# Two transformer layers on eight cores: paired scores, centred last weights, spread expert rows, one written order per engine, and zero products in TensorE's waits

**Profiler page.** The page is one execution under the profiler, slowest core; times in us unless marked ns, Lnnn a source line. Parts: engine busy times, 40 slices in busy tenths (PEclk is TensorE's granted clock), DMA queues, the critical chain, the costliest instruction groups (busy, mean ns, idle before and its releaser), DMA issues.

```text
span 127.7 us, 2953 instructions; the slowest of 8 cores (124.4 to 127.7 us)
## 1 busy us (share of the span) xinstructions
PE 103.7 (81%) x1046; PEld 73.2 (57%) x1046; DVE 87.5 (69%) x301; ACT 63.4 (50%) x169; POOL 50.1 (39%) x126
## 2 busy tenths in 40 slices
PE   2939980996999989993999439869999985898991
PEld 3928860875886964591444115547697662466650
DVE  6736216658798899534376505898899879898772
ACT  4021210376668142900046831999997795454630
POOL 6109000467549696030025602360000447756620
PEclk9995999589999999999599955899999999559996
DMA  4799999999999811594029910000000000000013
GB/s 94 201 257 250 207 283 392 332 316 344 341 346 344 298 59 26 136 129 47 0 55 144 125 13 0 0 5 0 0 5 0 0 5 0 0 0 3 3 41 123
DMA packets 6780, 15.72 MB, mean 123 GB/s; under 512 B 927, under 2 KB 5102, under 8 KB 5742
## 3 DMA queue, kind: packets, MB, share of 16 engines
q1 hardware_dynamic: 6766, 15.54, 46.1%
HBM read 12.91 MB, written 0.52 MB: 105 GB/s over the span
## 4 chain that ended last, share of the span: by engine, by line
PE 38%; DMA 18%; DVE 12%; SPq 9%; ACT 8%; POOL 6%; issue 6%; POOLq 0%; DVEq 0%; ACTq 0%
DMA router<-in_router 9%; DMA chosen<-tern_in 9%; SPq L315 4%; PE bank_A L414 3%; PE bank_A L491 3%; PE bank_A L523 2%; PE bank_A L328 2%; SPq L295 2%; DVE arena L973 2%; PE bank_A L368 2%; ACT arena L777 2%; PE bank_A L634 2%; PE bank_A L591 2%; DVE asum L1050 2%; PE bank_B L491 1%
## 5 line engine op out<-in xcount | busy, mean ns | idle before, releaser
L328 PE MATMUL bank_A<-ident,arena 128*128 128x128 f32 x32 | 7.4, 322 | 1.1 <-DVE arena L973 0.9
L846 POOL TENSOR_SCALAR x_rms<-f_mv 128x1 f32<-128x1 f32 x4 | 1.2, 294 | 16.7 <-DVE f_mv L978 16.7
L523 PE MATMUL bank_A<-chosen,arena 128*32 128x256 f32 x32 | 3.9, 574 | 4.7 <-DMA chosen<-tern_in 4.7
L718 ACT ACTIVATE wvo_in<-bank_A 128x512 f32<-128x512 f32 x2 | 1.2, 600 | 12.3 <-PE bank_A L491 12.3
L846 POOL TENSOR_SCALAR o_rstd<-o_mv 128x1 f32<-128x1 f32 x4 | 1.2, 310 | 13.7 <-DVE o_mv L978 13.7
L328 PEld LDWEIGHTS bank_A<-ident,arena 128*128 128x128 f32 x32 | 3.8, 157 | 3.8 <-DVE arena L973 1.6
L338 PE MATMUL bank_B<-identb 128*128 128x128 bf16 x40 | 4.1, 297 | 2.2 <-POOL ident L833 2.2
L777 ACT ACTIVATE arena<-bank_B,factor 128x512 f32<-128x512 f32 x8 | 5.5, 688 | 0.5 <-PE bank_B L581 0.3
L1192 DVE TENSOR_REDUCE mx<-bank_A 128x4 f32<-128x512 f32 x8 | 5.5, 682 | 0.3 <-PE bank_A L556 0.2
L1192 DVE TENSOR_REDUCE mx<-bank_B 128x4 f32<-128x512 f32 x8 | 5.4, 681 | 0.1
L777 ACT ACTIVATE arena<-bank_A,factor 128x512 f32<-128x512 f32 x8 | 5.5, 686 | 0.0
(11 more groups left out here) (244 smaller groups left out, 353.0 us busy)
## 6 DMA issues: line engine op xcount, KB each, us to landing
w<-in_w SPq DMA_DIRECT2D x8, 1024.0 KB, 20.0
chosen<-wvo_in SPq DMA_DIRECT2D x8, 128.0 KB, 4.0
chosen<-tern_in SPq DMA_DIRECT2D x8, 128.0 KB, 5.2
tern_in<-in_tern SPq DMA_DIRECT2D x1, 768.0 KB, 10.0
b<-in_b SPq DMA_DIRECT2D x5, 128.0 KB, 8.7
x<-in_x SPq DMA_DIRECT2D x4, 128.0 KB, 8.2
ctx<-in_ctx SPq DMA_DIRECT2D x4, 128.0 KB, 8.1
wqk<-in_wqk SPq DMA_DIRECT2D x1, 512.0 KB, 4.2
```

The source lines that it names most:

```text
L328: mm = pe.transpose(bank[:, c * P:(c + 1) * P], t[:, c * P:(c + 1) * P], w.ident[:])
L523: mm = pe.matmul(A[t][G * n:G * n + G, 0:D], w.perm32[t][:, G * n:G * n + G], w.res[p][:, (t % TP) * NG + n, :], start=False, stop=True, s ...
```

**Starting point.**

| what | value |
|---|---|
| time, median of 2 runs | 128.49 us (128.16 to 128.82) |
| the profiled execution: its time, and the span of its slowest core | 129.49 us, 127.7 us |
| spans of the 8 cores | 124.4 to 127.7 us |
| mean granted TensorE clock of that core | 0.897 |
| busy share of the span: PE, DVE, ACT, POOL | 81%, 69%, 50%, 39% |
| chain that ended last: PE, DMA, DVE, SPq (SyncE's queue), ACT, POOL | 38%, 18%, 12%, 9%, 8%, 6% |
| DMA, 0 to 10 us, 10 to 20 us, 20 to 30 us | 191, 251, 350 GB/s |
| DMA, 55 to 60 us (only the experts' rows) | 92 GB/s, engines 83% busy |
| granted clock, 60 to 65, 70 to 80, 108 to 116 us | 0.66, 0.70, 0.57 |

**Reference program.**

```python
x = x + L0_xattn(ctx, ctx, layernorm(x), ...)   # one head: softmax(q k^T / 16) v, with Wq, Wk, Wv, Wo, biases
x = x + L0_ffn(layernorm(x), ...)
x = x + L1_xattn(layernorm(x), ctx, ...)
x = x + L1_ffn(layernorm(x), ...)

# L0_ffn: 128 experts (32 x 4 sets); in each group of 32 tokens an expert takes its best token
logits = einsum('bntd,des->bntes', grouped, Wc) + bc + tie
perm = (logits == max(logits, axis=-3))
inner = relu(einsum('bnesd,esdf->bnesf', einsum('bntd,bntes->bnesd', grouped, perm), W1) + b1)
result = einsum('bnesd,bntes->bntd', einsum('bnesf,esdf->bnesd', inner, W2) + b2, perm)

# L1_xattn: 16 query heads of 16, 8 key heads; every projection is a bit_linear
def bit_linear(x, w):            # rms_norm, then 8-bit rows, and weights of -1, 0, 1
    xq = act_quant(rms_norm(x)); wq = weight_quant(w)   # weight_quant divides by mean(|w|)
    return einsum('bni,oi->bno', xq, wq)
out = layernorm(softmax(q k^T / 4) v) * gamma + beta;  return bit_linear(out, wo)

# L1_ffn: base product plus one of four low-rank terms, picked per token by a small router
base = x @ W.T
logits = l2norm(x @ Wp.T + bp) @ l2norm(sim) * scale
ret = softmax(logits) at its argmax, 0 elsewhere
return base + sum_i ret_i * (x @ Wd_i.T) @ Wu_i.T
```

**Patch.**

- Every engine, SyncE's queue too, gets its own written order. The ternary weights and the router's are loaded ahead of the rows, b1 and wc; wqk and wvo come first, x and ctx after them. 'cols' goes out on ScalarE's queue, and the b1, wc and rows loads each have a semaphore.
- Scores and exponentials: the keys of even and odd pairs of heads lie on rows 0 to 63 and 64 to 127, without zero padding, and each product takes 64 rows; products on the upper and the lower rows alternate, into two banks.
- The expert results go to every eighth partition (q:ES:QUADS) where they went to 16 neighbours; the logits' weights, bias and b2 are permuted to match. Their second staging tile is a new one, no longer tern_in.
- The last layer's weights have their column means taken off (centre), so that x3 is transposed as it is, with no normalization ahead of it; the factor 1/std is applied after the products, to the router's sums and at the output.
- The quantization scale takes amax and 1/rms separately (inverse, scale, reach); a step of VectorE goes, and GpSimd gets one. The split of the maxima moves to GpSimd, and both halves of c_kT are one copy on ScalarE.
- TensorE multiplies zeros (w.idle) at the start (24 products of 256 columns for 40 of 128) and at 15 places (keep, 67 products in all) and once in scores1 of tile 0 (8 products).

```diff
-                sp.dma_start(w.res[p][q * each:(q + 1) * each], w.res_by_quad[b][:, q % 2 * D:(q % 2 + 1) * D]).then_inc(s.shuffled, 16)
+                sp.dma_start(w.res[p][q:ES:QUADS], w.res_by_quad[b][:, q % 2 * D:(q % 2 + 1) * D]).then_inc(s.shuffled, 16)
...
+SP_ORDER = """
+    wqk wvo x.0 x.1 ctx.0 ctx.1 tern router.0 x.2 ctx.2 rows b2 x.3 wc wd wu ctx.3 w2.0 b1.0 b1.1 b1.2 b1.3 w1.0 w1.1 w1.2 w1.3 w2.1 w2.2 w2.3
+"""
+PE_ORDER = """
+    keep.3.3 fold_qk keep.3.5 ctx_T.0 ctx_T.1 fold_vo keep.3.5 x_T.0 fold_bias keep.4.2 x_T.1 queries.0 queries.1 keep.6.4 tern_total values.0
...
+    heads_T.0 weighted.1 max_T.3 weights1.2 weights0.3 heads_T.1 weighted.2 weights1.3 heads_T.2 keep.0.4 weighted.3 keep.0.8 heads_T.3 keep.0.10
+    o_rounded_T.0 o_rounded_T.1 keep.3.3 o_project.0 o_project.1 o_rounded_T.2 x3_T.0 x3_T.1 o_project.2 joint.0 joint.1 keep.1.4 o_rounded_T.3 base.0
+    o_project.3 x3_T.2 x3_T.3 joint.2 joint.3 base.1 base.3 down_T.0 base.2 down_T.1 up.0 down_T.2 up.1 down_T.3 up.2 up.3
+"""
...
+    def spin(bank, count):
+        for _ in range(count):
+            pe.matmul(bank[:, 0:D], w.idle[:, 0:P], w.idle[:], start=True, stop=True)
+    def keep(unit):
+        bank, count = unit
+        spin((A + Bk)[bank], count)
...
+    def centre(_):
+        pe.wait_ge(s.small, 2)
+        pe.wait_ge(s.x1n, 1)
+        for c in range(DC):
+            mm = pe.matmul(Bk[0][:, 0:W_END], w.ones[:], w.wd[:, c, :], start=(c == 0), stop=(c == DC - 1))
+        mm.then_inc(s.small_ps, 1)
...
-            bank = (Bk, A)[n % 2][t]
-            for h in range(4 * (n % 2), 4 * (n % 2) + 4):
-                mm = pe.matmul(bank[:, (h % 4) * P:(h % 4 + 1) * P], w.qT[t][:, h, :], w.kT[t][:, n // 2, h // 2, :],
-                               start=True, stop=True)
-            mm.then_inc((s.msc0, s.msc1)[n % 2], 1)
+            for h in range(4):
+                for row, bank, done in ((0, Bk, s.msc0), (ROWS64, A, s.msc1)):
+                    mm = pe.matmul(bank[t][:, h * P:(h + 1) * P], w.qT[t][row:row + ROWS64, 4 * half + h, :],
+                                   w.kT[t][row:row + ROWS64, 2 * half + h // 2, :], start=True, stop=True)
...
+            for c in range(2):
+                for row, bank in ((0, A), (ROWS64, Bk)):
+                    pe.matmul(bank[t][:, c * 2 * P:(c + 1) * 2 * P], w.kT[t][row:row + ROWS64, 2 * half + c, :],
+                              w.qT[t][row:row + ROWS64, 4 * half + 2 * c:4 * half + 2 * c + 2, :].rearrange("p h t -> p (h t)"),
+                              start=True, stop=False, skip_group_check=True)
...
-        pe.wait_ge(s.dx, t + 1)
-        transposed(Bk[t], w.dx[t], s.dx_ps)
+        pe.wait_ge(s.x3, t + 1)
+        transposed(Bk[t], w.x[:, t, :], s.dx_ps)
...
-    def x3_norm(t):
-        normalize("d", t, w.dx[t], w.x[:, t, :], s.d_rstd, s.dx)
...
-        dve.tensor_tensor(w.out[t], A[t][:, 0:D], w.x[:, t, :], ALU.add).then_inc(s.out, 1)
+        dve.scalar_tensor_tensor(w.out[t], A[t][:, 0:D], w.rstd["d"][t][:], w.x[:, t, :], ALU.mult, ALU.add).then_inc(s.out, 1)
```

More of the change, by code:

```diff
@@ L42 @@
 C4 = KV // 2
+ROWS64 = P // 2
 PROJ = 64
@@ L52 @@
 QUANT_EPS = 1e-5
+TOP = 127.0
 NORM_EPS = 1e-12
@@ L71 @@
[L71 to L79, removed]
@@ L107 @@
[L107 to L117, removed]
@@ L123, in offsets, with sequence @@
+"""
+def sequence(text):
+    words = [word.split(".") for word in text.split()]
+    return [(name, tuple(map(int, unit)) if len(unit) == 2 else int(unit[0]) if unit else 0) for name, *unit in words]
+ORDERS = {"SP": sequence(SP_ORDER), "PE": sequence(PE_ORDER), "ACT": sequence(ACT_ORDER), "POOL": sequence(POOL_ORDER), "DVE": sequence(DVE_ORDER)}
 def offsets(widths):
@@ L137, with experts, slots @@
     pass
+def experts(t):
+    return t.rearrange("p (q j) -> p j q", q=QUADS)
+def slots(t):
+    return t.rearrange("p (j q) -> p j q", q=QUADS)
 def flat(t):
@@ L156 @@
 SEMAPHORES = """
[L157 to L163, removed]
+    idle ld_qk ld_vo ld_rows ld_tern ld_last res0 res1 shuffled out stored ident fold_ps bv_bc asum router_in small_ps small bo cT_ps xn cT
+    xT_ps xT folds qk_ps u_ps qk sc probs pT_ps probsT u att x1n x1T_ps x1T lg_ps permT pm_ps pbd hi lo gathered chosen hps by_token
+    hT_ps hbd rps c_y c_tps c8 tern kv klo vraw kt_ps perm32 scat y xq_ps x8 kT qp qlo2 qt_ps qT0 qT1 mx0 mx1 msc0 msc1 mxd mx_ps mxT
+    heads v1 exp0 exp1 esc0 esc1 pv oT o_ps o_y oq_ps oqT wo x3 dx_ps dxT fin dn dn_ps dnT up rec tern_scaled te nmax c_sq c_scale c_deq
+    khi blank scale deq qhi ob o_sq o_scale pj ssp rn d ex pool_step xb norm qlo x_mv x_rstd r_mv r_rstd c_rms f_mv rms o_mv o_rstd
+    o_rms d_mv d_rstd o_deq guarded vector_step order c_amax o_amax x_amax ld_cols ld_wc ld_b1
 """
@@ L241, in program @@
         w.hbd = wqk[:].rearrange("p (b n) -> p b n", b=EBLOCKS)
-        w.res_by_quad = [t[:, k * 2 * D:(k + 1) * 2 * D] for t in (wvo_in, tern_in) for k in range(BANKFULS // 2)]
+        w.res_by_quad = [t[:, k * 2 * D:(k + 1) * 2 * D] for t in (wvo_in, staged) for k in range(BANKFULS // 2)]
         w.A, w.Bk = ([ctx.enter_context(nc.psum_tensor(f"bank_{n}{t}", [P, 512], F32)) for t in range(T)] for n in "AB")
@@ L281, in transfers, with wqk, x, context @@
     x_in, c_in, out = (t.rearrange("(b t) d -> t b d", t=P) for t in (a.x, a.ctx, a.out))
-    def tile(t):
+    def wqk(_):
+        sp.dma_start(w.wqk[:], a.wqk).then_inc(s.ld_qk, 16)
+    def x(t):
         sp.dma_start(w.x[:, t, :], x_in[:, t, :]).then_inc(loads.x[t], 16)
+    def context(t):
         sp.dma_start(w.ctx[:, t, :], c_in[:, t, :]).then_inc(loads.ctx[t], 16)
-    tile(0)
-    sp.dma_start(w.wqk[:], a.wqk).then_inc(s.ld_qk, 16)
-    sp.dma_start(w.cols[:], a.cols).then_inc(s.ld_qk, 16)
@@ L290, in transfers @@
-    tile(1)
-    sp.dma_start(w.wvo_in[:], a.wvo).then_inc(s.ld_vo, 16)
-    sp.dma_start(w.rows[:], a.rows.partition_broadcast(P)).then_inc(s.ld_rows, 16)
-    sp.dma_start(w.wc[:], a.wc).then_inc(s.ld_rows, 16)
-    for n in range(QUAD):
-        sp.dma_start(w.b1[EB * PG * n:EB * PG * (n + 1)], a.b1[n].partition_broadcast(EB * PG)).then_inc(s.ld_rows, 16)
-    sp.dma_start(w.tern_in, a.tern).then_inc(s.ld_tern, 16)
-    sp.dma_start(w.router[:], a.router).then_inc(s.ld_tern, 16)
-    tile(2)
@@ L299, in transfers, with wvo, rows, wc @@
-    sp.dma_start(w.b2[:], a.b2).then_inc(s.ld_last, 16)
-    sp.dma_start(w.wd[:, :, 0:W_L], a.wd).then_inc(s.ld_last, 16)
-    sp.dma_start(w.wu[:], a.wu).then_inc(s.ld_last, 16)
-    tile(3)
-    for k in range(CHUNKS):
+    def wvo(_):
+        sp.dma_start(w.wvo_in[:], a.wvo).then_inc(s.ld_vo, 16)
+    def rows(_):
+        sp.dma_start(w.rows[:], a.rows.partition_broadcast(P)).then_inc(s.ld_rows, 16)
+    def wc(_):
+        sp.dma_start(w.wc[:], a.wc).then_inc(s.ld_wc, 16)
+    def b1(n):
+        sp.dma_start(w.b1[EB * PG * n:EB * PG * (n + 1)], a.b1[n].partition_broadcast(EB * PG)).then_inc(s.ld_b1, 16)
@@ L304, in transfers, with tern, router, wu @@
+    def tern(_):
+        sp.dma_start(w.tern_in, a.tern).then_inc(s.ld_tern, 16)
+    def router(_):
+        sp.dma_start(w.router[:], a.router).then_inc(s.ld_tern, 16)
+    def wu(_):
+        sp.dma_start(w.wu[:], a.wu).then_inc(s.ld_last, 16)
+    def b2(_):
+        sp.dma_start(w.b2[:], a.b2).then_inc(s.ld_last, 16)
+    def wd(_):
+        sp.dma_start(w.wd[:, :, 0:W_L], a.wd).then_inc(s.ld_last, 16)
+    def w1(k):
         part = slice(k * CHUNK, (k + 1) * CHUNK)
         sp.dma_start(w.w1[:, part], a.w1[:, part]).then_inc(loads.w1[k * HALVES // CHUNKS], 16)
-    for k in range(CHUNKS):
+    def w2(k):
@@ L307, in transfers @@
         part = slice(k * CHUNK, (k + 1) * CHUNK)
         sp.dma_start(w.w2[:, part], a.w2[:, part]).then_inc(loads.w2[k * HALVES // CHUNKS], 16)
-    each = ES // QUADS
+    stages = dict(wqk=wqk, x=x, ctx=context, wvo=wvo, rows=rows, wc=wc, b1=b1, tern=tern, router=router, b2=b2, wd=wd, wu=wu, w1=w1, w2=w2)
+    for stage, unit in ORDERS["SP"]:
+        stages[stage](unit)
     for p in range(PAIRS):
@@ L352, in fold_qk @@
                                start=(e == 0), stop=(e == DC - 1))
-        mm.then_inc(s.fold_ps, 1)
+        pe.wait_ge(s.order, 1)
+        pe.matmul(Bk[1][:, DC:DC + 1], w.order[:], w.cols[:, COL["bc"]], start=True, stop=True).then_inc(s.fold_ps, 1)
     def fold_vo(_):
@@ L383, in router_fold, with b2_order @@
         pe.matmul(A[2][:, 192:192 + NR + NE], w.bp_rep[:], w.simx[:], start=True, stop=True).then_inc(s.small_ps, 1)
+    def centre(_):
[4 more added lines that the diff above has]
+        mm.then_inc(s.small_ps, 1)
+    def b2_order(_):
+        pe.wait_ge(s.order, 1)
+        pe.wait_ge(s.ld_last, 16 * 3)
+        pe.wait_ge(s.x1n, 2)
+        pe.matmul(Bk[1][:, 0:D], w.order[:], w.b2[:], start=True, stop=True).then_inc(s.small_ps, 1)
     def ctx_T(t):
@@ L438, in logits @@
         if t == 0:
-            pe.wait_ge(s.ld_rows, LD_ROWS)
+            pe.wait_ge(s.order, 2)
         for c in range(DC):
```

(63 more changed lines are left out.)

343 lines of the change are left out of this document (181 added, 162 removed), and 3 rows, old and new, of the table REST.

**Forecast.** No engine bounds the whole span, but a chain through TensorE's fixed order, broken by three transfers. 4 + 6 + 1.5 + 1.5 + 2.5 - 2.5 (centring, permuting b2, overrun) = 13 us: 128.5 becomes 115.5 us, range 110 to 121.

**After the run.** New time over old: 0.9076, so faster.

| what | kernel before | changed kernel |
|---|---|---|
| median time | 128.71 us (127.79 to 131.11, 10 runs) | 118.88 us (116.35 to 122.86, 11 runs) |
| ratio | 1 | 0.9076, 95% interval 0.9014 to 0.9138 |
| spans of the 8 cores | 124.4 to 127.7 us | 111.6 to 116.8 us |
| their mean granted clocks | 0.897 to 0.931 | 0.971 to 0.998 |
| busy share of PE, DVE, ACT, POOL on the slowest core | 81%, 69%, 50%, 39% | 86%, 67%, 54%, 47% |

The change takes 9.2% off the time; the ratio puts it at 116.8 us (0.9076 x 128.7). Seven of its eleven executions were slower ones, in most of which the cores of one die ran longer and at a lower granted clock; the ratio leaves such executions out on both sides, while the two medians as they stand are 9.8 us apart.

What follows compares the result with a forecast made beforehand.

Steps and rivals of the forecast that it cites:

- clearly faster: Whole kernel: faster by over 2%, chance 0.94.
- Expert rows: Last expert rows of each pair: spread transfers land in about 2.5 us instead of 5.39 and 6.01, 6 us less together.
- Start: Router's weights, holding back all work from 8.2 to 20.3 us, overtake about 1.05 MB of loads: 4 us less.
- Heads: From 90 to 100 us: pairing takes a third or more off PE; maxima and exponentials stay, so some 1.5 us less.
- Tail: At the end: x3 no longer waits for its deviation, normalization and the statistics ahead: about 1.5 us less.
- Clock: Zero products hold TensorE at 2.4 GHz from 108 to 116 us, up to 3 us; with dips elsewhere 2.5 us less.
- zero products that overrun: Zero products that outlast the wait they fill: a cost of about 1 us.
- The strongest way to slower: Engine orders fit badly, fixed orders stall, also on GpSimd's longer chain, spread rows land no sooner: about 132 us; slower 0.02.

**Why the prediction was right in its total, and missed in its terms.**

The main cause of the shorter time is the one line that spreads the expert rows over every eighth partition. In the kernel before, that line alone took 7.5 us off (ratio 0.9419, 0.9365 to 0.9474; that kernel leaves out the order of weights that matches the new places, and does the same amount of work). In the changed kernel, putting the rows back on 16 neighbours cost 9.2 of the 11.9 us gained. A transfer of 128 KB to 16 neighbouring partitions landed after 4.3 us at the median, one to every eighth partition after 2.4 us. TensorE keeps its order, so at the products that add the rows to x it stands until the last rows have landed, once for each pair of tiles: 3.72 and 2.10 us with neighbours, 0.66 us and nothing with the rows spread. The Trainium skill, page "SBUF — State Buffer", section "Door 1: The DMA port swizzle", says which partitions share one of 16 ports: by it 16 neighbours reach 4 ports and every eighth partition reaches 8. The traces go that way: from 50 to 55 us the DMA engines of one core moved 144 GB/s and were busy all the time with neighbours, and 165 GB/s at a busy share of 0.60 with the rows spread. No run here took a third pattern, so that ports and not another property of the pattern decide is not shown.

The prediction gave 115.5 us, from 110 to 121; the ratio puts the kernel at 116.8. The forecast of clearly faster held, but that 13 us came so near 11.9 is in good part luck: the rows gave 3 us more than their term, the clock 1 us more, and the other terms, 5.5 us together, gave nothing. Times of stretches below are medians of the eight cores of one execution.

- **Expert rows, forecast 6 us: right in mechanism, too small.** About 2.5 us to land was right (2.4). The forecast took 3 + 3.5 us off the chain and stopped there. A wait on TensorE costs more than itself: after 3.72 us without work the same 16 products took 1.93 us instead of 1.05, and the granted clock from 58 to 66 us was 0.67. The Trainium skill, page "TensorE: Matmul & The Clock Gate", Part 1, has two levels, 1.2 GHz after idle time and 2.4 GHz in sustained work; the doubled times agree. When zero products filled those waits, with the rows still on neighbours, the stretch from the experts' results to the first scores fell from 32.4 to 30.35 us, so the clock is about 2 us of it. Measured are 7.5 us in the kernel before and 9.2 us in the changed one; beyond waits and clock they hold what the first pair's earlier rows let start earlier.
- **Start, forecast 4 us: this step failed.** It read the 12.09 us for which the router's weights were under way as time in which all work was held back. TensorE on that core worked on until 18.6 us and stood 3.71 us; on another core it stood 1.72 us. The weights did land about as much earlier as forecast, at 13.4 us instead of 18.1, but nearly nothing of it was passed on. On that core of the changed kernel the chain waits for the x of the fourth tile instead, which lands at 17.5 us, and TensorE is busy 43.4 of the first 45.2 us where before it was busy 36.3 of 45.3: more work stands ahead of the experts' results now, the gathers of tiles 2 and 3 (done by 44.6 us, before only at 48.4 to 50.3), centring, the permuted b2 and zero products. The results' products started at 45.05 us instead of 46.1, so 1 us came of the 4. Putting the other loads ahead of the router's again moved that start to 51.0 us and cost 7.1 us, which shows that the new engine orders need the early router; it doesn't make it a gain over the kernel before.
- **Heads, forecast 1.5 us: this step failed, too small.** It read nearly equal busy times (9.90, 9.33 and 8.74 of 10 us) as three engines that each hold the stretch, and took maxima and exponentials for the limit of what pairing can give. From the first scores to the last weighted product the kernel took 21.1 us after 25.8 (with the spread rows alone added to the kernel before 25.8 too), while maxima and exponentials kept their 10.8 and 10.7 us. Doing the scores' and weights' products twice in the changed kernel, which gives TensorE back the work that pairing took off it, brought the heads to 24.4 us on every core: pairing is worth 3.3 of the 4.7 us. The other 1.4 us came with work that stands outside the stretch now, 25 operations of VectorE and 16 of ScalarE.
- **Tail, forecast 1.5 us: centring is worth this and more, but the stretch went the other way.** When x3 of two tiles waited for its deviation again, the kernel was 2.7 us slower and the tail 2.6 us longer. Yet from the last weighted product to the end the changed kernel takes 22.85 us where the kernel before took 21.25. What was left out is GpSimd: 13.92 us busy there for 11.47 on the two cores compared, and on the slowest core's chain from 94.0 to 108.0 us without a break. That charge was only named in the way to slower, never put into the sum. That GpSimd's chain sets the tail is read from the trace; no run moved work off it.
- **Clock, forecast 2.5 us less 1 us for zero products that overrun: near in size, wrong in place.** Taking the zero products out of the waits cost 2.5 us by ratio where the rows lay on neighbours, and 2.9 us by the medians of the cores in the changed kernel. The forecast expected it in the tail, where TensorE's 7.21 us of work at a clock of 0.57 were to shrink. But the tail takes 22.85 us with them and 23.05 us without, although its clock is 0.945 instead of 0.82 at the median of the cores. What the zero products gave shows ahead of it: the experts' results start at 45.05 us instead of 47.3. How much of those 2.25 us is the clock (1.00 on seven of eight cores, instead of 0.96 or less on seven) and how much the arrival of weights, which differs by core, is not separated. That the size came out is luck. No run shows the 1 us of overrun by itself.
- **The strongest way to slower, 132 us**, did not come, but half of it is there: with neither spread rows nor zero products in the waits the change is worth nothing (ratio 0.9988, 0.9937 to 1.0038). Its heads are 3.5 us shorter than those of the kernel before (22.25 for 25.8), and this is paid out again: the experts' results start 1.15 us later, the way from there to the first scores takes 1.45 us longer, and the tail 1.45 us.

So 11.9 us are, in round numbers, 9 from the rows and 2.5 to 3 from the clock, with the rest about even. The forecast of 13 had 6, 1.5 net and 5.5 in their place.

**What to carry to other kernels.**

A small transfer between SBUF tiles is worth spreading over partitions that lie far apart when its landing ends a wait; the destination's order can be anything that a weight's columns can be permuted to match, so it costs little (here two products, 0.60 us, to permute b2). Price a wait of TensorE with the clock that it loses behind it. Filling a wait with products of zeros pays where TensorE's own work sets the pace behind it; in the tail it raised the clock from 0.82 to 0.945 and left the stretch within 0.2 us. When engines are about equally busy in a stretch, ask which of their work could stand elsewhere before one is ruled out as the bound; and when work moves to an idle engine late in a kernel, add up its chain of small operations: thirty of 0.2 to 0.7 us, with the gaps between them, were 14 us here.

**What the runs showed of the hardware.**

- One landing that is 1.9 us shorter, met twice, took 7.5 us off a 129 us kernel. Behind the waits the granted clock of one core had been 0.67 from 60 to 65 us and 0.51 from 70 to 75 us; with the rows spread it was 1.00 there.
- Products of zeros that fill a wait kept the products behind it at full speed: 34 of 256 columns took 3.87 us, the expert rows were still awaited for 0.73 us after them, and the 16 products that had taken 1.93 us took 1.05.
- Products written as two runs of four, one on either half of the rows, started in alternation, 0.01 to 0.05 us apart, each 0.22 to 0.23 us long: which lines stand next to each other in a kernel isn't yet the order in which they start.
- The cores of one execution lay 5.2 us apart (111.6 to 116.8 us), after 3.3 us in the kernel before. The slowest had stood 2.09 us in the experts' hidden layer at 42.4 us, ahead of the products with the second half of the weights; two more stood there for 1.82 and 0.38 us and ended at 114.6 and 114.2, the other five at 111.6 to 113.7. That the weights reach the cores at different times is what this suggests; no run varied it.
